# Three of eighty pair lookups widened to 128 pairs, and the edge steps moved within TensorE's order

**Profile.** How to read it: one execution, slowest core, us unless ns; L and a number is a source line. 1 busy time by engine, 2 the same in 40 slices (tenths; PEclk the granted TensorE clock), 3 DMA queues, 4 the chain that set the end, 5 groups by cost and what they waited for, 6 DMA issues and landing times.

```text
span 230.0 us, 3629 instructions; the slowest of 8 cores (225.0 to 230.0 us)
## 1 busy us (share of the span) xinstructions
PE 209.7 (91%) x1307; PEld 126.5 (55%) x1307; DVE 135.3 (59%) x384; ACT 107.2 (47%) x220; POOL 118.7 (52%) x103
## 2 busy tenths in 40 slices
PE   8599999999989999999999999999098899998990
PEld 5344444444435544444446888887077657733870
DVE  1331231230396594799999996482498689696211
ACT  2264484571057565608407699999014230400011
POOL 6477887878883288888888788404003300010000
PEclk9999999999999999999999999999769999999996
DMA  5999999999999999999998999998922400001011
GB/s 109 271 269 287 299 240 301 289 271 308 314 328 295 333 326 341 329 333 329 327 314 262 287 282 349 368 218 36 144 55 60 146 26 23 23 23 31 1 48 48
DMA packets 22954, 49.69 MB, mean 216 GB/s; under 512 B 6581, under 2 KB 9266, under 8 KB 21266
## 3 DMA queue, kind: packets, MB, share of 16 engines
q1 hardware_dynamic: 19632, 48.13, 69.3%
q0 software_dynamic: 2880, 1.05, 4.4%
q10 hardware_dynamic: 418, 0.21, 0.4%
HBM read 42.46 MB, written 6.83 MB: 214 GB/s over the span
## 4 chain that ended last, share of the span: by engine, by line
POOL 48%; issue 19%; DVE 12%; PE 11%; DMA 7%; ACT 1%; ACTq 0%
POOL arena L375 47%; PE ps L595 5%; DMA arena<-adj,arena 3%; DMA arena<-shift 3%; PE ps L522 2%; PE ps L489 2%; DVE arena L1187 2%; DMA arena<-x,arena 2%; DVE arena L1089 1%; DVE arena L1166 1%; DVE arena L910 1%; ACT L806 1%; POOL arena L380 1%; DVE arena L932 1%; PE ps L495 0%
## 5 line engine op out<-in xcount | busy, mean ns | idle before, releaser
L375 POOL DMA_INDIRECT arena<-adj,arena x80 | 110.1, 1376 | 42.9 <-issue 39.4
L434 PE MATMUL ps<-arena 128*128 128x512 f16 x496 | 108.4, 379 | 0.2 <-ACT arena L686 0.2
L434 PEld LDWEIGHTS ps<-arena 128*128 128x128 fp8e4 x496 | 48.2, 98 | 57.6 <-ACT arena L686 0.7
L522 PE MATMUL ps<-arena 128*128 128x256 f16 x512 | 59.4, 278 | 0.0
L522 PEld LDWEIGHTS ps<-arena 128*128 128x128 fp8e4 x512 | 50.6, 100 | 7.9 <-issue 0.8
L686 ACT ACTIVATE arena<-arena 128x1024 fp8e4<-128x1024 f32 x30 | 31.7, 1057 | 37.4 <-DMA arena<-adjT 36.8
L1073 DVE SCALAR_TENSOR_TENSOR arena<-arena 128x1024 fp8e4<-128x1024 f32 x26 | 31.0, 1225 | 10.7 <-DMA arena<-adj 10.7
L879 DVE SCALAR_TENSOR_TENSOR arena<-arena 128x512 f16<-128x512 f32 x16 | 11.1, 694 | 29.9 <-ACT arena L695 29.9
L595 PE MATMUL ps<-arena 128*128 128x256 f16 (+1 forms) x144 | 21.5, 308 | 0.0
L595 PEld LDWEIGHTS ps<-arena 128*128 128x128 f16 x144 | 13.9, 98 | 6.7 <-issue 0.2
L747 ACT ACTIVATE arena<-ps,arena 128x256 f16<-128x256 f32 x16 | 7.2, 467 | 19.7 <-PE ps L522 19.7
(11 more groups left out here) (202 smaller groups left out, 146.5 us busy)
## 6 DMA issues: line engine op xcount, KB each, us to landing
arena<-adjT SPq DMA_DIRECT2D x30, 512.0 KB, 12.8
arena<-adj SPq DMA_DIRECT2D x13, 1024.0 KB, 15.9
arena<-x SPq DMA_DIRECT2D x16, 256.0 KB, 9.5
arena<-x SPq DMA_DIRECT2D x4, 1024.0 KB, 9.3
acc_tab<-arena SPq DMA_DIRECT2D x16, 256.0 KB
y_tab<-arena SPq DMA_DIRECT2D x16, 128.0 KB, 4.2
arena<-adj,arena POOLq DMA_INDIRECT x80
arena<-adjT SPq DMA_DIRECT2D x4, 256.0 KB, 8.6
```

Of the source, the lines that this page charges most:

```text
L375: pool.indirect_dma_start(valid[:, c:c + 1], None, adj_flat, bass.IndirectOffsetOnAxis(ap=idx[:, c:c + 1], axis=0)).then_inc(s_valid, 16)
L434: r = nc.tensor.matmul(ps[:, n % 4 if n >= 8 else n, :], adjT8[:, j, n * P:(n + 1) * P], xhl[:, j, part], start=(j == part == 0), stop=(j ...
L522: r = nc.tensor.matmul(ps[:, y_bank(k), 0:OWN], sym8[:, j, k * P:(k + 1) * P], own[:, j, part], start=(j == part == 0), stop=(j == NB - 1 ...
```

**Timings so far.**

| | before |
|---|---|
| median of 3 runs | 234.14 us (232.25 to 234.27) |
| the profiled execution, span of core 0 (slowest) | 230.0 us |
| spans of cores 0 to 7 | 230.0, 226.0, 227.9, 227.1, 227.5, 225.0, 225.1, 225.6 us |
| mean granted TensorE clock of the same cores | 0.976, 0.984, 0.972, 0.983, 0.978, 0.988, 0.984, 0.984 |
| busy: PE, DVE, ACT, POOL | 91%, 59%, 47%, 52% |
| DMA: moved, mean rate | 49.69 MB, 216 GB/s |

**Computes.**

```python
# x: (2048, 512), adj: (2048, 2048) of zeros and ones, pairs: (10000, 2)
sub, obj = pairs[:, 0], pairs[:, 1]
q = (x[sub] @ Wq.T + bq).reshape(-1, 8, 64)
k = (x[obj] @ Wk.T + bk).reshape(-1, 8, 64)
scores = zeros((8, n, n)).at[:, sub, obj].set(((q * k).sum(-1) / 8).T)
scores = where(adj == 0, -inf, scores)          # diagonal: 1e-7
x = layernorm(x + (softmax(scores, axis=2).sum(axis=0) / 8) @ x)

m = (adj + adj.T) / 2 + eye
dinv = m.sum(axis=1) ** -0.5
x = layernorm(x + (1e-8 * ones @ (dinv[:, None] * m * dinv[None, :])) @ x)
```

**Patch.** The pairs are split: 77 lookups of 125 pairs (partition-major, as before) and three of 128, of which the last has 119 real pairs and 9 repeated ones, whose codes are multiplied by 0. The three are issued after the first 38. Index arithmetic is done for the two parts apart, and `valid` and `code` are cleared first. Prefix counts, filling, pair rows, transposition, projection, score rows and row sums come three to seven quarters of a y tile sooner on TensorE; VectorE's and ScalarE's lists are reordered to suit. On TensorE the first half product of row block 1 now comes ahead of the changed rows of block 0.

```diff
-EP, EC = 125, 80
+EP, EC = P, 80
+LONG, LONG_P = 77, 125
+TAIL = EC - LONG
+REST = E - LONG * LONG_P
...
-assert EP * EC == E and (1 << LOG_N) == N and HEADS * DK == D
+assert (TAIL - 1) * P < REST <= TAIL * P and (1 << LOG_N) == N and HEADS * DK == D
...
-        raw, idx, valid = m_([EP, EC, 2], i32), m_([EP, EC], i32), m_([EP, EC])
+        raw, raw_tail = m_([LONG_P, LONG, 2], i32), m_([P, TAIL, 2], i32)
+        idx, valid = m_([EP, EC], i32), m_([EP, EC])
+        real = m_([P, 1])
...
-        s_raw, s_w, s_bias = sem("pairs_loaded"), sem("w_loaded"), sem("bias_loaded")
+        s_raw, s_tail, s_w, s_bias = sem("pairs_loaded"), sem("last_pairs_loaded"), sem("w_loaded"), sem("bias_loaded")
...
+        SPLIT_AT = 38
+        LOOKUPS = list(range(SPLIT_AT)) + list(range(LONG, EC)) + list(range(SPLIT_AT, LONG))
...
+        def rows_of(c):
...
+            return LONG_P if c < LONG else P
...
             triangle(upper16, ALU.is_gt, 1, -1)
+            link(G.memset(real, 1.0))
+            link(G.affine_select(out=real, in_=real, compare_op=ALU.is_gt, fill=0.0, base=REST - (TAIL - 1) * P,
+                                 pattern=[[0, 1]], channel_multiplier=-1))
             G.memset(ones16, 1.0).then_inc(s_const, 1)
+            pool.wait_ge(s_cleared, 2)
             pool.wait_ge(s_idx, 1)
-            for c in range(EC):
-                pool.indirect_dma_start(valid[:, c:c + 1], None, adj_flat,
-                                        bass.IndirectOffsetOnAxis(ap=idx[:, c:c + 1], axis=0)).then_inc(s_valid, 16)
+            for c in LOOKUPS:
+                if c == LONG:
+                    pool.wait_ge(s_idx, 2)
+                pool.indirect_dma_start(valid[0:rows_of(c), c:c + 1], None, adj_flat,
+                                        bass.IndirectOffsetOnAxis(ap=idx[0:rows_of(c), c:c + 1], axis=0)).then_inc(s_valid, 16)
...
                 times_m(k, q * QUARTER, (q + 1) * QUARTER)
-                if (k, q) == (10, 0):
+                if (k, q) == (8, 1):
                     prefix()
-                elif (k, q) == (11, 1):
+                elif (k, q) == (9, 3):
                     fill()
+                elif (k, q) == (10, 1):
+                    pair_rows()
                 elif (k, q) == (11, 3):
-                    pair_rows()
-                elif (k, q) == (12, 3):
                     transpose_edges()
-                elif (k, q) == (13, 1):
+                elif (k, q) == (12, 1):
                     project()
-                elif (k, q) == (14, 1):
+                elif (k, q) == (13, 2):
                     score_rows()
-                elif (k, q) == (15, 1):
+                elif (k, q) == (14, 2):
                     row_sums()
...
             product(0, range(4, NB), parts[0][1], 0)
+            product(1, range(NB), parts[1][1], 1)
             changed_rows(0, parts[0][1], 0)
-            product(1, range(NB), parts[1][1], 1)
             changed_rows(1, parts[1][1], 1)
...
-            act.dma_start(raw, pairs.rearrange("(p c) f -> p c f", p=EP)).then_inc(s_raw, 16)
+            act.dma_start(raw, pairs[0:LONG * LONG_P].rearrange("(p c) f -> p c f", p=LONG_P)).then_inc(s_raw, 16)
...
+            last = pairs[LONG * LONG_P:E]
+            for k in range(TAIL):
+                many = min(P, REST - k * P)
+                act.dma_start(raw_tail[0:many, k], last[k * P:k * P + many]).then_inc(s_tail, 16)
+            act.dma_start(raw_tail[many:P, TAIL - 1], pairs[0:P - many]).then_inc(s_tail, 16)
...
             high_y(7)
-            for k in range(8, 13):
+            for k in range(8, 12):
                 high_v(2 * k - 10)
                 high_v(2 * k - 9)
                 high_y(k)
             act.wait_ge(s_count, 1)
             edges_found = act.value_load(count[0:1, 0:1], min_val=0, max_val=E + OVER * EP)
             high_edges()
+            high_y(12)
+            high_v(14)
+            high_v(15)
             act.wait_ge(s_var0, 1)
...
+            V.memset(valid, 0.0).then_inc(s_cleared, 1)
+            V.memset(code, 0.0).then_inc(s_cleared, 1)
...
+            def indices(loaded, at, rows, cols):
...
+                flat = loaded.rearrange("p c f -> p (c f)")
+                link(V.tensor_tensor(flat, flat, shiftI[0:rows].to_broadcast([rows, 2 * cols]), ALU.add))
+                link(V.tensor_single_scalar(flat, flat, N - 1, ALU.bitwise_and))
+                to = idx[0:rows, at:at + cols]
+                link(V.tensor_single_scalar(to, loaded[:, :, 0], LOG_N, ALU.logical_shift_left))
+                V.tensor_tensor(to, to, loaded[:, :, 1], ALU.bitwise_or).then_inc(s_idx, 1)
...
-            flat = raw.rearrange("p c f -> p (c f)")
-            link(V.tensor_tensor(flat, flat, shiftI[0:EP].to_broadcast([EP, 2 * EC]), ALU.add))
-            link(V.tensor_single_scalar(flat, flat, N - 1, ALU.bitwise_and))
-            link(V.tensor_single_scalar(idx, raw[:, :, 0], LOG_N, ALU.logical_shift_left))
-            V.tensor_tensor(idx, idx, raw[:, :, 1], ALU.bitwise_or).then_inc(s_idx, 1)
+            indices(raw, 0, LONG_P, LONG)
...
-            dve.wait_ge(s_idx, 1)
-            link(V.tensor_scalar(code, idx, 1.0, None, ALU.add))
+            dve.wait_ge(s_tail, 16 * (TAIL + 1))
+            indices(raw_tail, LONG, P, TAIL)
+            dve.wait_ge(s_idx, 2)
+            dve.wait_ge(s_cleared, 2)
+            V.tensor_scalar(code[0:LONG_P, 0:LONG], idx[0:LONG_P, 0:LONG], 1.0, None, ALU.add).then_inc(s_code, 1)
+            link(V.tensor_scalar(code[:, LONG:EC], idx[:, LONG:EC], 1.0, None, ALU.add))
...
+                dve.wait_ge(s_code, 2)
...
+            V.tensor_tensor(code[:, EC - 1:EC], code[:, EC - 1:EC], real, ALU.mult).then_inc(s_code, 1)
...
             low_y(6)
+            pick_valid()
             low_y(7)
-            pick_valid()
             low_w(1)
             low_y(8)
+            slot_hots()
             low_v(4)
             low_v(5)
             low_y(9)
-            slot_hots()
-            low_y(10)
             slot_indices()
             low_v(6)
             compare_pairs()
             dve.wait_ge(s_count, 1)
             edges_found = dve.value_load(count[0:1, 0:1], min_val=0, max_val=E + OVER * EP)
+            low_y(10)
+            low_v(7)
+            low_v(8)
             low_y(11)
-            low_v(7)
             low_edges()
-            low_y(12)
-            low_v(8)
-            old_rows()
             low_v(9)
             low_v(10)
+            low_y(12)
+            old_rows()
             attention_scores()
             low_y(13)
             low_v(11)
             maxima()
             edge_values()
+            low_v(12)
             low_y(14)
-            low_v(12)
             slot_factors()
+            row_scales()
             low_y(15)
             for b in range(13, NB):
                 low_v(b)
-            row_scales()
             slot_rows()
```

More of the change, by code:

```diff
@@ L189, in gnn_resnorm_kernel @@
         s_whi, s_wlo = sem("w_hi"), sem("w_lo")
-        s_idx = sem("edge_indices")
+        s_idx, s_cleared, s_code = sem("edge_indices"), sem("edge_cells_cleared"), sem("edge_codes")
         s_valid, s_picked, s_payload = sem("edges_looked_up"), sem("valid_edges_picked"), sem("slot_payload")
@@ L404, in general_path @@
                         pool.wait_ge(g_mark, 16 * c)
-                    pool.indirect_dma_start(edge_tab, bass.IndirectOffsetOnAxis(ap=idx[:, c:c + 1], axis=0),
-                                            ones32[0:EP], None).then_inc(g_mark, 16)
+                    pool.indirect_dma_start(edge_tab, bass.IndirectOffsetOnAxis(ap=idx[0:rows_of(c), c:c + 1], axis=0),
+                                            ones32[0:rows_of(c)], None).then_inc(g_mark, 16)
                 for b in range(NB):
```

**Estimate beforehand.** TensorE was taken as the bound, standing at the prefix counts of the lookups. Gains of 2.4 + 1.0 + 0.5 + 1.1 less 0.5 us of new waits make 4.5 us of 234.1: 229.6 us, between 225.8 and 233.8.

**Effect.** Run time went up by 2.7%.

The kernel became slower. Its median is 241.06 us (238.47 to 254.42, four runs) against 234.20 us before (232.25 to 251.22, four runs); the ratio is 1.027, 95% interval 1.018 to 1.035. Measured again beside other kernels, it was 1.019 times the kernel before (1.012 to 1.026). Single runs in which one die was disturbed lie far above the rest; ratios leave them out, medians don't.

A forecast was written before the change was run, and what follows sets the result against it.

The forecast's parts named there:

- Three lookups of 128 make GpSimd's second pause go: GpSimd's lookups: the first filling holds 41 lookups, the remaining 39 just fit the second, so the 8.52 us pause goes.
- The data land near 155.5 us, the flags stand near 158 us: Ahead of the prefix: the last lookup starts near 148.5 us instead of 157, data land near 155.5, flags near 158.
- TensorE waits 3.7 us for the flags, and half of the slow clock behind it goes: At the prefix, reached near 154.3 us: 3.7 of the 6.13 us wait stay; gain 2.4 + 1.0 us.
- The wait for the gathered x shrinks by half, that for the row changes goes: Behind the prefix on TensorE: two waits of 1.1 us each, one shrinking, one going; gain 0.5 + 1.1 us.
- 0.5 us of new small waits: On TensorE under the changed order: new small waits take 0.5 us off the gain.
- The strongest way to be slower: the pause stays, and TensorE ends 2 us later, at 236 us: At the prefix: flags still at 166.5 us, TensorE stands 12 us, ends at 236 us; slower by over 1%: 0.11.

**Why the prediction was wrong.**

The forecast was 229.6 us, between 225.8 and 233.8; the kernel took 241.06 us. The main cause of the loss: the low parts of two y tiles (VectorE computes a tile's low part once TensorE has finished the tile) stand in VectorE's list ahead of steps that TensorE needs sooner. They stood there before too, and cost nothing, because TensorE had finished these tiles by then. With the projection moved into the middle of tile 12, VectorE waited for the end of that tile before it computed the attention scores. TensorE then waited 4.2 us for them, on every core, and another 0.6 to 2.0 us at the row sums for the same reason one tile on. With VectorE's list alone put right, TensorE's work from the prefix to the last changed rows took 60.9 us instead of 67.6 us, 6.7 us less; with only the attention scores put ahead of the low part of tile 12, the kernel went from 1.019 to 0.997 times the time before.

The steps of the forecast, one by one. ("Flags" are what VectorE makes of the landed lookups, and what the prefix counts on TensorE read.)

- **Three lookups of 128 make GpSimd's second pause go.** Right. One pause came after 41 lookups and none after 80, on all cores; the last lookup started 12.5 us sooner on core 0 and 3.5 to 8.5 us sooner on the others. With this part of the change alone the kernel took 230.1 us, 0.985 times the time before. It is the part that gained.
- **The data land near 155.5 us, the flags stand near 158 us.** Near enough on core 0 (154.5 and 157.0 us), but by two errors that cancel, which is luck: the last lookup started at 144.5 us and not 148.5, and took 10.1 us to land, not 6.84. The 6.84 us was one core's reading; other cores of the same profile had up to 11.2 us. What sets this time stays open.
- **TensorE waits 3.7 us for the flags, and half of the slow clock behind it goes.** The wait was 4.2 us on core 0 and up to 5.2 us on others. Of the slow clock nothing went: the 48 matmuls behind it took 7.75 us, 0.161 us each, as the 0.163 us before.
- **The wait for the gathered x shrinks by half, that for the row changes goes.** The second held: no core waited there any more. The first didn't: TensorE waited 2.7 us on core 0 instead of 1.1, with 1.6 us of half clock behind it, and 4.1 us on core 5 instead of 1.0. The gathers now start 5 to 9 us sooner on these two cores, and the second one on core 0 took 6.3 us to land instead of 3.8. On core 5 the DMA share was 1.0 to 1.2 while they ran, and 0.6 to 0.7 before. That this traffic is the reason was not tested.
- **0.5 us of new small waits.** This is the step that failed. The new waits were 4.2 + 0.7 us on core 0, with 3.2 us of half clock behind the first: 8 us. The forecast compared distances on TensorE's list alone (five quarters between projection and score rows, where four had been enough) and took VectorE's list for settled. But `low_y(12)` stands ahead of `attention_scores()` in that list, and TensorE's new list leaves tile 12 unfinished at the projection; the two weren't laid side by side. With four quarters there had been no slack either: on core 6 of the kernel before the attention scores were ready at 187.8 us, and TensorE came to the score rows at 187.85 us.
- **The strongest way to be slower: the pause stays, and TensorE ends 2 us later, at 236 us.** The sum does not come out of its own terms: 6.2 us more tile work behind unchanged flags, less 1.6 us of waits that were to go, is 4.6 us, some 239 us. With the pause kept and the steps moved it took 245.6 us. In the whole change the pause went, and the loss came another way.

Why did moving the steps bring nothing even with VectorE's list right (232.4 us, against 230.1 us for the new lookups with the steps at their old places)? With the steps moved, TensorE reached the prefix near 154.5 us, but ran it only at 159.4 us, when the flags were there (medians of 8 cores): 5 us of waiting and its half clock were bought. At the old place TensorE came at 160.3 us and waited 0 to 2.2 us. A reading that fits, argued and not tested by itself: both kernels follow the same chain from the landed lookups on, so the earlier place moves the waiting and doesn't shorten it. That these two kernels differ at all is not shown: their runs overlap.

An odd core doesn't explain the loss. In the profiled execution core 1 was 4.3 us behind the next, held up before 105 us (TensorE busy 18.0 of 24 us from 60 to 84 us, where cores 0 and 6 had 24.0). Such a core also appeared in kernels with other lists. When the whole change was measured again, the profile showed no such core, the 4.2 us stood on all eight, and the kernel was still 1.9% slower. How much of the first measurement's 2.7% the odd core holds, and what holds it up, stays open.

**What to carry to other kernels.**

A step moved on one engine's in-order list must be read against every other list: for each wait that the other engine meets before the step's partner, ask whether what it waits for still comes earlier. Here the costly line, the low part of tile 12, stood ahead of the attention scores before and after; what changed was TensorE's side of it. An idle stretch of the same length on every core (4.2 us eight times) is a hint at such an order, as the waits for DMAs varied from core to core (0 to 4.1 us for the gathered x). It is only a hint: the wait at the row sums had the same cause and varied from 0.6 to 2.0 us. And measure the parts of a change apart: here the new lookups alone were worth -1.5% and the moved steps alone +5.1%, and together they made +1.9 to +2.7%.

**What the runs showed of the hardware.**

- GpSimd's indirect DMAs paused after 39 lookups of 125 elements, twice, for 5.5 to 8.7 us, on all cores. With three of 128 among them the first pause came after 41, and the next 39 of 125 ran without one, on all cores. If the pause comes when a fixed total is full, the two counts say only that one of 128 takes less than two thirds of what one of 125 takes. One sum that fits, an estimate: 26 entries for one of 125 (25 + 1) and 9 for one of 128 (8 + 1) give 39 x 26 = 1014 and 38 x 26 + 3 x 9 = 1015 where the pauses came, both below the 40 x 26 = 1040 of a fortieth. No run varied the count further. The Trainium skill, "DMA: Bandwidth & Descriptors", section "Why a DMA increments its semaphore by 16 and not by 1", states that the number of engines is the largest k up to 16 that divides the slowest dimension of both access patterns, with an exception on trn2 for some direct copies; by that rule 125 runs on 5 engines with 25 elements each and 128 on 16 with 8. The two counts of the traces fit that rule, as they fit any weight of a 128 below two thirds; the engines themselves were not looked at.
- A lookup of 128 took GpSimd 0.95 to 0.97 us where its neighbours of 125 took 1.21 us (core 0). The data of the last lookup of 125 landed 6.8 to 11.2 us after its start in the kernel before.
- The granted clock fell to 0.50 behind a wait of 4.17 us and stayed there for the score rows and most of the 32 matmuls behind them: 3.2 us lost on core 0, 1.6 us on core 6. The Trainium skill, "TensorE: Matmul & The Clock Gate", Part 1, has the same two levels, 1.2 and 2.4 GHz, and says the default is the lower one and activity releases it. On the two levels the trace agrees, with 0.50 behind the wait and 1.00 ahead of it.
